# Row maxima masked on TensorE and taken several heads at once, V weighted in two visits per quad

**Profile.** The page is one execution under the profiler, slowest core; times in us unless marked ns, Lnnn a source line. Parts: engine busy times, 40 slices in busy tenths (PEclk is TensorE's granted clock), DMA queues, the critical chain, the costliest instruction groups (busy, mean ns, idle before and its releaser), DMA issues.

```text
span 551.7 us, 11095 instructions
## 1 busy us (share of the span) xinstructions
PE 452.9 (82%) x2873; PEld 214.2 (39%) x2873; DVE 400.0 (73%) x1515; ACT 273.7 (50%) x487; POOL 276.5 (50%) x473
## 2 busy tenths in 40 slices
PE   3877967868795898789889798987889878987984
PEld 1333423423232343234355344553356433552433
DVE  3887759899875879588856796676856777665843
ACT  2443630346544556465646365453646446453680
POOL 4723200136888789786326632365325643365460
PEclk9988996689988888799999999998989999997997
DMA  5398500054428455635765648246673468454274
GB/s 167 94 272 279 141 2 2 1 194 109 127 85 248 112 140 196 182 110 147 240 188 101 143 147 245 66 99 163 213 192 56 115 160 266 115 101 101 87 206 121
DMA packets 87008, 79.07 MB, mean 143 GB/s; under 512 B 10960, under 2 KB 74500, under 8 KB 86856
## 3 DMA queue, kind: packets, MB, share of 16 engines
q1 hardware_dynamic: 77040, 74.33, 46.2%
q0 software_dynamic: 6656, 3.38, 5.2%
q10 hardware_dynamic: 3272, 0.90, 0.8%
HBM read 39.78 MB, written 43.65 MB: 151 GB/s over the span
## 4 chain that ended last, share of the span: by engine, by line
PE 34%; DVE 20%; DMA 14%; issue 12%; POOL 12%; ACT 4%; SPq 2%; DVEq 0%; ACTq 0%; POOLq 0%
DVE bank L527 7%; PE bank L1060 6%; POOL probs L794 5%; PE bank L1048 5%; PE bank L1028 4%; POOL slot_rows L766 4%; PE bank L1010 4%; PE bank L1107 4%; PE bank L985 3%; PE bank L1100 3%; DMA Q<-in_zeros_dram 3%; DMA Q<-m_dram 3%; DMA rope<-ffn_rows 3%; ACT probs L904 2%; DMA qk_dram<-parts 2%
## 5 line engine op out<-in xcount | busy, mean ns | idle before, releaser
L527 DVE CUSTOM_DVE_ANT_0 bank<-bank,amask 128x128 f32<-128x128 f32 (+3 forms) x512 | 239.6, 514 | 88.8 <-PE bank L1028 85.0
L904 ACT ACTIVATE probs<-bank 128x512 f32<-128x512 f32 x320 | 185.3, 599 | 204.2 <-PE bank L1048 195.5
L794 POOL TENSOR_SCALAR_AFFINE_SELECT probs<-probs 128x256 f32<-128x256 f32 (+1 forms) x320 | 129.8, 494 | 198.1 <-ACT probs L904 196.3
L1028 PE MATMUL bank<-K,Q 96*128 96x128 bf16 (+3 forms) x512 | 132.3, 320 | 25.5 <-DVE rmax L527 15.9
L1048 PE MATMUL bank<-Q,K 96*128 96x512 bf16 (+3 forms) x512 | 128.9, 316 | 15.2 <-DMA Q<-m_dram 10.0
L1060 PE MATMUL bank<-probs,vaug 128*32 128x512 f32 (+3 forms) x1024 | 101.1, 470 | 25.2 <-POOL probs L794 25.2
L1048 PEld LDWEIGHTS bank<-Q,K 96*128 96x128 bf16 x512 | 46.9, 101 | 113.3 <-issue 55.8
L1028 PEld LDWEIGHTS bank<-K,Q 96*128 96x128 bf16 x512 | 47.8, 102 | 72.7 <-DVE rmax L527 34.0
L766 POOL DMA_INDIRECT slot_rows<-xrow,slot x64 | 65.1, 1017 | 12.7 <-issue 12.7
L527 DVE DVE_READ_ACCUMULATOR2_ANT rmax<- 128x1 f32 x512 | 71.3, 139 | 0.0
L782 POOL DMA_INDIRECT ffn_rows<-eo,back x32 | 49.9, 1559 | 12.7 <-issue 9.1
(11 more groups left out here) (112 smaller groups left out, 423.2 us busy)
## 6 DMA issues: line engine op xcount, KB each, us to landing
qk_dram<-parts SPq DMA_DIRECT2D x48, 384.0 KB
Q<-qk_dram SPq DMA_DIRECT2D x32, 288.0 KB
K<-qk_dram SPq DMA_DIRECT2D x32, 288.0 KB
o_dram<-osb SPq DMA_DIRECT2D x28, 256.0 KB
ffn_rows<-zrow SPq DMA_DIRECT2D x9, 256.0 KB, 3.9
slot_rows<-zrow SPq DMA_DIRECT2D x8, 264.0 KB, 5.5
dsp<-slot_rows SPq DMA_DIRECT2D x8, 264.0 KB, 4.8
res<-in_L_attn_x_dram SPq DMA_DIRECT2D x8, 256.0 KB, 2.9
```

The lines of the kernel that those rows point to most:

```text
L527: v.tensor_tensor_reduce(bank[:, c:c + n], bank[:, c:c + n], amask[:, S - n:S], 1.0, -BIG, ALU.add, ALU.max, rmax[:, j % 2, 4 * h + qt:4 * ...
L794: p.affine_select(out=tile, in_=tile, compare_op=ALU.is_ge, fill=0.0, base=0, pattern=pattern, channel_multiplier=-1).then_inc(s["probs_ma ...
L904: a.activation(probs[:, j % 2, u * 512:(u + 1) * 512], bank_b[u % 2][:], ACT.Exp, scale=SCALE).then_inc(s["exp_done"], 1)
L1028: ins = t.matmul(bank_a[a % 3][:, c:c + P * (qt + 1)], Q[0:KROWS, j, h, qt * P:(qt + 1) * P], K[0:KROWS, j, h, 0:P * (qt + 1)], start=True ...
```

**Old kernel.**

| what | before |
|---|---|
| time, median of 3 runs | 557.05 us (555.95 to 558.05) |
| profiled execution, span on the core | 551.7 us |
| TensorE busy | 452.9 us (82%) |
| VectorE busy | 400.0 us (73%) |
| GpSimd busy | 276.5 us (50%) |
| ScalarE busy | 273.7 us (50%) |
| DMA over the span | 79.07 MB, 143 GB/s |
| chain that ended last, by engine | PE 34%, DVE 20%, DMA 14%, issue 12%, POOL 12%, ACT 4% |

**Reference program.**

```python
q = _apply_rope(heads(xn @ Wq)); k = _apply_rope(heads(xn @ Wk)); v = heads(xn @ Wv)
scores = jnp.einsum('bhqd,bhkd->bhqk', q, k) / dk ** 0.5
scores = jnp.where(causal, scores, -jnp.inf)
attn = jax.nn.softmax(scores, axis=-1)
out = jnp.einsum('bhqk,bhkd->bhqd', attn, v)
attention = merge(out) @ Wo
...
x = x + attention + experts(xn)     # top_k(router(xn), 2), capacity 512, relu between two matmuls
```

**Change tried.**

- The causal mask is no longer added by VectorE while it takes the maxima. After each `scores_a` matmul TensorE accumulates identity x mask (bf16) onto the diagonal 128 columns in PSUM.
- VectorE takes the maxima by plain reductions over several heads of one query tile: 7 instructions per quad instead of 16 that each also read back an accumulator. Three PSUM banks hold these scores as before, now as a pair of banks and a lone one, used in turn.
- The maxima go from `negm` straight into the two rows of Q by two DMAs, without the way through DRAM, and `scores_a` contracts 72 rows, so these rows need not be zeroed by a DMA.
- The projections, rope and split of a sequence are made two sequences ahead instead of one.
- `weigh_v` is placed at `u` 3 (tile 0) and 6 (tiles 1, 2, 3) instead of 2, 4, 6, 8.

```diff
-    AUNITS = [(h, tiles) for h in range(4) for tiles in ([(0, 0), (1, P)], [(2, 0)], [(3, 0)])]
+    AUNITS = [(3, (0, 1)), (0, (0, 1, 2, 3)), (3, (2, 3)), (2, (0,)), (1, (0, 1, 2, 3)), (2, (1,)), (2, (2, 3))]
     NA = len(AUNITS)
-    A_BESIDE = [2, 1, 1, 1, 1, 2, 1, 1, 1, 1]
+    A_AT = [0, 1, 2, 4, 5, 7, 8]
...
+        def a_unit(a):
+            qt, heads = AUNITS[a]
+            n = P * (qt + 1)
+            base = a_pair if a % 2 == 0 else a_lone
+            step = n if n != 384 else 512
+            return qt, heads, n, base, step
...
-                sp.dma_start(Q[MROW:MROW + 2, j].rearrange("p h n -> p (h n)").bitcast(F32), zeros_in).then_inc(slot_loaded[j], 16)
...
             def rowmax(b, j, a):
-                for qt, c in tiles:
-                    n = P * (qt + 1)
-                    v.tensor_tensor_reduce(bank[:, c:c + n], bank[:, c:c + n], amask[:, S - n:S], 1.0, -BIG, ALU.add, ALU.max,
-                                           rmax[:, j % 2, 4 * h + qt:4 * h + qt + 1]).then_inc(s["rowmax_done"], 1)
+                v.tensor_reduce(rmax[:, j % 2, :].rearrange("p (h t) -> p h t", t=TS)[:, heads[0]:heads[-1] + 1, qt],
+                                base[:, 0:len(heads) * step].rearrange("p (h n) -> p h n", n=step)[:, :, 0:n],
+                                AXX, ALU.max).then_inc(s["rowmax_done"], 1)
...
-            def store_max(b, j):
-                g = QUADS * b + j
-                act.wait_ge(s["negm_ready"], 2 * g + 2)
-                act.dma_start(m_dram[bass.ds(g * 16, 16), :], negm[:].rearrange("p k q -> p (k q)")).then_inc(s["m_stored"], 16)
-
             def load_max(b, j):
                 g = QUADS * b + j
-                act.wait_ge(s["m_stored"], 16 * g + 16)
-                act.wait_ge(s["rowmax_done"], 16 * (g + 1))
-                act.dma_start(Q[MROW:MROW + 2, j].rearrange("p h (t q) -> p (h t) q", q=P),
-                              m_dram[bass.ds(g * 16, 16), :].rearrange("a (k q) -> k a q", k=2)).then_inc(m_loaded[j], 16)
+                act.wait_ge(s["negm_ready"], 2 * g + 2)
+                for k in range(2):
+                    act.dma_start(Q[MROW + k:MROW + k + 1, j].rearrange("p h (t q) -> p (h t) q", q=P),
+                                  negm[:, j % 2, k, :]).then_inc(m_loaded[j], 16)
...
-                        if u in (3, 6):
-                            step = store_max if u == 3 else load_max
+                        if u == 3:
...
             def scores_a(b, j, a):
-                before_it = 16 * g + 4 * (a // 3) + (0, 2, 3)[a % 3]
-                at_least(pe, s["rowmax_done"], before_it - 4 + (2, 1, 1)[a % 3])
+                qt, heads, n, base, step = a_unit(a)
+                at_least(pe, s["rowmax_done"], NA * g + (0, -1, 1, 2, 3, 4, 5)[a])
...
-                for qt, c in tiles:
-                    ins = t.matmul(bank_a[a % 3][:, c:c + P * (qt + 1)], Q[0:KROWS, j, h, qt * P:(qt + 1) * P],
-                                   K[0:KROWS, j, h, 0:P * (qt + 1)], start=True, stop=True)
+                for i, h in enumerate(heads):
+                    t.matmul(base[:, i * step:i * step + n], Q[0:MROW, j, h, qt * P:(qt + 1) * P],
+                             K[0:MROW, j, h, 0:n], start=True, stop=False)
+                    ins = t.matmul(base[:, i * step + n - P:i * step + n], identb[:], maskb[:], start=False, stop=True)
                 ins.then_inc(s["a_ready"], 1)
...
-                        if u in (2, 4, 6, 8):
-                            if j > 0:
-                                weigh_v(b, j - 1, u // 2 - 1)
-                            elif begun(b):
-                                weigh_v(b - 1, 3, u // 2 - 1)
+                        if u in (3, 6):
+                            for kt in ((0,) if u == 3 else (1, 2, 3)):
+                                if j > 0:
+                                    weigh_v(b, j - 1, kt)
+                                elif begun(b):
+                                    weigh_v(b - 1, 3, kt)
```

More of the change, by code:

```diff
@@ L72, in build @@
     MROW = TERMS * DK
-    KROWS = 96
+    BROWS = MROW + 2
     SCALE = float(DK) ** -0.5
@@ L117, in sem @@
             return ctx.enter_context(nc.semaphore(name))
[L119 to L124, removed]
+        a_pair = ctx.enter_context(nc.psum_tensor("a_pair", [P, 1024], F32))
+        a_lone = ctx.enter_context(nc.psum_tensor("a_lone", [P, 512], F32))
+        banks = [ctx.enter_context(nc.psum_tensor(f"bank{i}", [P, 512], F32)) for i in range(5)]
+        bank_a = [a_pair[:, 0:512], a_pair[:, 512:1024], a_lone[:, 0:512]]
+        bank_b = banks[0:2]
+        bank_o = banks[2]
+        bank_proj = banks[3]
+        bank_misc = banks[4]
+        def a_unit(a):
[4 more added lines that the diff above has]
+            return qt, heads, n, base, step
         ident = sb("ident", [P, P])
@@ L129, in build @@
         sinT = sb("sinT", [P, S])
-        amask = sb("amask", [P, S])
+        amask = sb("amask", [P, P])
+        maskb = sb("maskb", [P, P], BF16)
+        identb = sb("identb", [P, P], BF16)
         tri = sb("tri", [P, P])
@@ L185, in build @@
         rmax = sb("rmax", [P, 2, 16])
-        negm = sb("negm", [16, 2, P], BF16)
+        negm = sb("negm", [16, 2, 2, P], BF16)
         probs = sb("probs", [P, 2, NU * 512])
@@ L229, in sequences, with prepared @@
                 body(b, b >= EXPERT_FROM)
-            with eng.Fori(EXPERT_FROM + 1, B - 1) as b:
+            with eng.Fori(EXPERT_FROM + 1, B - 2) as b:
                 body(b, True)
+            body(B - 2, True)
             body(B - 1, False)
+        def prepared(b, j):
+            if j == 0 and isinstance(b, int) and b == 0:
+                return 1
+            if j == 1 and isinstance(b, int) and b == 0:
+                return 2
+            if j == 0 and not (isinstance(b, int) and b + 2 > B - 1):
+                return b + 2
+            return None
         def is_last(b):
@@ L354, in body @@
                     load_expert(e, 0)
-                if not last:
-                    store_parts(b + 1, 0)
+                prep = prepared(b, 0)
+                if prep is not None:
+                    store_parts(prep, 0)
                 if begun(b):
                     store_o(b - 1, 3)
-                if not last:
-                    store_parts(b + 1, 1)
-                if begun(b):
                     finish_gather(b - 1)
+                else:
+                    store_parts(prep, 1)
                 if not last:
                     next_slot(b, 0)
+                if begun(b) and prep is not None:
+                    store_parts(prep, 1)
+                if not begun(b):
+                    store_parts(prepared(b, 1), 0)
                 if experts:
@@ L378, in body @@
                     next_slot(b, 1)
+                if not begun(b):
+                    store_parts(prepared(b, 1), 1)
                 if begun(b):
@@ L391, in body @@
                     store_o(b, 2)
-            sp.wait_ge(s["rows_set"], 4)
+            sp.wait_ge(s["rows_set"], 2)
             store_parts(0, 0)
@@ L490, in _ @@
             dve.wait_ge(s["attn_loaded"], 16 * 7)
+            v.tensor_copy(maskb[:], amask[:]).then_inc(s["masks_cast"], 1)
+            dve.wait_ge(s["ident_loaded"], 16)
+            v.tensor_copy(identb[:], ident[:]).then_inc(s["masks_cast"], 1)
             for w, wr in ((wq, wqr), (wk, wkr)):
@@ L533, in neg_max @@
                 dve.wait_ge(s["mt_ready"], g + 1)
-                at_least(dve, s["m_stored"], 16 * g)
-                v.tensor_scalar(negm[:, 0, :], bank_misc[0:16, 0:P], -1.0, None, ALU.mult).then_inc(s["negm_ready"], 1)
+                at_least(dve, m_loaded[(j + 2) % 4], 32 * b + (32 if j > 1 else 0))
+                v.tensor_scalar(negm[:, j % 2, 0, :], bank_misc[0:16, 0:P], -1.0, None, ALU.mult).then_inc(s["negm_ready"], 1)
                 dve.wait_ge(s["negm_ready"], 2 * g + 1)
-                v.scalar_tensor_tensor(out=negm[:, 1, :], in0=bank_misc[0:16, 0:P], scalar=-1.0, in1=negm[:, 0, :],
+                v.scalar_tensor_tensor(out=negm[:, j % 2, 1, :], in0=bank_misc[0:16, 0:P], scalar=-1.0, in1=negm[:, j % 2, 0, :],
                                        op0=ALU.mult, op1=ALU.subtract).then_inc(s["negm_ready"], 1)
@@ L648, in body @@
                 for j in range(QUADS):
+                    prep = prepared(b, j)
+                    prep_before = prepared(b, j - 1) if j > 0 else None
                     for a in range(NA):
@@ L653, in body @@
                             rowmax(b + 1, j - 2, a)
-                        if a == 2 and j < 3:
+                        if a == 1 and j < 3:
                             neg_max(b, j + 1)
-                        elif a == 2 and not last:
+                        elif a == 1 and not last:
                             neg_max(b + 1, 0)
[L658 to L667, removed]
+                        if prep_before is not None and a in (0, 2):
+                            split(prep_before, 1, 1 + a // 2)
```

(73 more changed lines are left out.)

21 lines of the change are left out of this document (8 added, 13 removed).

**Effect.** Slower: a run takes 3.0% more time than it did.

The changed kernel took 572.58 us (median of 4 runs, 569.27 to 574.92), the kernel before 556.5 us beside it. The ratio is 1.030, with a 95% interval of 1.024 to 1.037: 3% slower.

A forecast was written before the change was run, and what follows sets the result against it. TensorE was taken as the fullest engine over most of the span, with VectorE and GpSimd filling two stretches. Gains of 6 us at the start, 6 before the experts and 8 with experts made 20 us: 537 us, range 518 to 558.

The forecast's parts named there:

- sequences 0 to 2: The 12 quads before the experts: VectorE waits shorten but GpSimd stays, about 0.5 us per quad, 6 us gained.
- VectorE's saving: Row maxima: seven plain reductions take 6.5 us per quad instead of 10.3, over 100 us of VectorE in all.
- The shorter waits: In 20 quads with experts, shorter waits for maxima and DMAs outweigh the masks by 0.4 us each, 8 us gained.
- The masks' size: 16 mask matmuls per quad on TensorE: 0.055 us each if weights load in the shadow, 28 us over 32 quads.
- The start: Between 80 and 110 us, VectorE busy with the first two quads' maxima: some 6 us saved.
- The way to the slower side: Mask weight loads not hidden: 0.11 us per mask, 56 us, idle time swallowing about 40; 567 us; chance of slower 0.14.

**Why the prediction was wrong.**

The forecast was 537 us, within 518 to 558, and the kernel took 572.6. The step that failed is that a lighter VectorE would shorten TensorE's waits by more than the masks cost. The main cause of the 3% is instead two costs of about 2% each on TensorE, the fullest engine, with no measurable gain from VectorE against them. (A quad is 4 heads of a sequence; there are 32.) The mask matmuls are one cost: taking them out brought a kernel with 16 plain reductions per quad from 558.4 us to 547.8, and the whole change from a ratio of 1.030 to 1.012. The coarse pieces in a pair of banks are the other: cut into pieces of at most 512 columns over three single banks in turn, with everything else as changed, 572.6 us became 561.5. Both at once were not taken out of the whole change. A third loss of 9.5 us, in sequence 0, stayed in both of these runs and is not explained.

Where the forecast went wrong by stretches: up to the first exponential 6 us were to be gained, and 6.5 were. In sequences 0 to 2 it saw 6 us gained, and they took 8.8 more. In sequences 3 to 7 it saw 8 us gained, and they took 17.3 more.

- **VectorE's saving was oversized.** The prediction summed the old maximum's own duration and its read-back, 10.3 us per quad, and came to over 100 us saved. VectorE's busy time fell by 43.0 us. The new side was right in such durations: 205.2 us for 32 quads are 6.4 us, forecast 6.5. The old side was not, as VectorE's timeline of the kernel before shows (start, duration):

```profile
386.29 0.56 DVE L527 CUSTOM_DVE_ANT_0 bank<-bank,amask 128x384 f32<-128x384 f32 x1
386.76 0.14 DVE L527 DVE_READ_ACCUMULATOR2_ANT rmax<- 128x1 f32 x1
386.76 0.69 DVE L501 TENSOR_TENSOR rope<-bank,cosT 128x512 f32<-128x512 f32 x1
387.37 0.69 DVE L527 CUSTOM_DVE_ANT_0 bank<-bank,amask 128x512 f32<-128x512 f32 x1
387.97 0.14 DVE L527 DVE_READ_ACCUMULATOR2_ANT rmax<- 128x1 f32 x1
387.97 0.69 DVE L515 TENSOR_TENSOR parts<-qk,parts 128x512 bf16<-128x512 f32 x1
```

  The read-back and the next instruction start together, and the next one starts before the old has ended. A piece of 512 columns costs 387.97 - 387.37 = 0.60 us with its read-back, and not 0.699 + 0.141. Counted from start to start (medians where the next instruction follows at once), the 16 old pieces of a quad cost 4 x (0.22 + 0.38 + 0.52 + 0.62) = 6.9 us and the 7 new ones 3 x 1.14 + 0.87 + 0.60 + 2 x 0.47 = 5.8: about 1.1 us saved per quad, an estimate of 35 us in all. In the trace a masked maximum is two instructions, 512 of each, and the second, 0.14 us by its own duration, cost nothing here.

- **The shorter waits did not give back more than the masks took.** The forecast let the shorter waits outweigh the masks by 0.4 us per quad with experts. VectorE's relief bought no time. With the maxima as 16 plain reductions, in place of VectorE's mask and maximum, and two V visits in both, VectorE was busy 378.9 us in place of 400.2, half of the relief of the whole change, and the kernel took 547.8 us against 544.7. With experts TensorE is busy some 52 of 60 us and VectorE 43, so a piece of the maxima that is ready sooner often finds TensorE in other work; this reason is argued and not shown. The idle time that the gain was to come from was itself misread: 20 quads with experts were given 12.8 us each, but sequences 3 to 6 took 248.3 us for 16, so 15.5 each, with some 2.2 us idle and not 1.8.

- **The masks' size was right, and what was to outweigh them did not come.** The mask matmuls move the next start by 0.06 us, forecast 0.055, so their weights do load in the shadow: a mask's weight load takes 0.105 us in the mean, and the one at 526.66 us runs beside the matmul that started at 526.65. Of their 30 us (512 such steps) some 10 landed on the time: 1.9% in the whole change, 2.1% in the kernel with plain reductions, 1.2% in the kernel before. The rest went into idle time, as the forecast supposed (17.3 us of it in the kernel before), and, it seems, into the granted clock, which it did not name.

- **The banks were missing from the sum.** The prediction took fewer, longer reductions as pure gain. A piece of 1,024 columns fills two of the three banks, and the next piece for the pair needs all of it reduced, 1.22 us. TensorE's idle time for maxima rose from 15.9 to 23.7 us, though VectorE was less busy, and fell to 4.3 with pieces of at most 512 columns over three banks.

- **The start came as forecast and went again.** The first exponential came 6.5 us sooner, forecast 6. Sequence 0 then took 9.5 us more. It is in TensorE's busy time, 49.2 us in place of 39.4, and not in its idle time; the clock was a little lower, 0.84 in place of 0.87, which may be a part of it. The preparation of two sequences is not the main part (57.2 us with one ahead), the wide pieces are not (59.1 us with narrow ones), and neither are the masks (58.7 us without them); with four V visits it took 55.6 us. The kernel with 16 pieces, maxima through DRAM and the old placement took 48.0. What in the rest of the change costs these 9 to 11 us stays open.

- **Two parts were not priced at all.** Two V visits in place of four made the kernel before 2.1% faster, as TensorE's idle time for GpSimd fell from 25.2 to 8.7 us; in the whole change they gained nothing measurable, as the last two quads took 21.8 us in place of 15.8 at a lower clock. Preparing two sequences ahead saved 1.7%, with 10.7 us less wait for loads of K. This gain, like the sooner start, hides more loss than the 3% shows.

- **The direct way of the maxima was not tested by itself**, nor were the 72 rows. TensorE's idle time for the maxima's DMA fell from 10.0 to 2.3 us and that for the zeroed rows, 8.8 us, went, while 8.0 us for loads of K came.

- **The way to the slower side named the wrong cause.** It took weight loads that are not hidden, and 567 us. The loads were hidden: the 0.11 us per mask, twice the prediction's 0.055, was the author's estimate, and the measured step is 0.06 us. The time, 572.6 us, lay above 567 too. That chance, 0.14 for slower, came true for other reasons.

**What to carry to other kernels.**

Relief for an engine with slack may be worth nothing, as here, and what it moves to the fullest engine costs time even in steps of 0.06 us with hidden weight loads and beside 14% of idle time: a fifth to a third of it landed here. Fewer and longer pieces in a pair and a lone bank came with a longer turnaround: TensorE stood 23.7 us for maxima, and 4.3 with pieces of at most 512 columns over three banks. Count how long a producer waits for the piece that holds its bank, not only what the consumer saves per instruction. And take what an instruction costs from the start of the next one, not from its own duration: a masked maximum of 512 columns cost 0.60 us, where its own duration and its read-back's add up to 0.84.

**What the runs showed of the hardware.**

- Less work on TensorE came with a lower granted clock: 0.929 with the masks and 0.900 without them in the same kernel, 0.922 and 0.940 for the kernel before without and with them, and 0.873 to 0.877 against 0.898 to 0.913 for the whole change without and with them. Here 512 matmuls that were taken away gave back some 10 of their 30 us; how much of the rest is the clock and how much idle time was not separated.
- In the last two quads the two V visits ran at a granted clock of 0.62 and the four at 0.91. TensorE had stood in several gaps of 0.3 to 0.7 us between its bursts of V matmuls, waiting for exponentials and a copy; the one visit of 24 matmuls took 2.79 us there, at a granted clock of 0.50, and 1.50 us at 531.41 us, at 1.00. What lowered the clock was not shown.
